# Patch stage: the row root ahead of the statistics on GpSimd, and two low weight pieces of DVE behind the last tile

**Profile.** One profiled execution on the slowest core, in us unless ns is written; L12 is line 12 of the kernel. 1 busy time (PEld: TensorE's weight loads), 2 busy tenths in 40 slices (PEclk: granted clock), 3 DMA queues, 4 the chain that ended last, 5 costly groups with the idle time before them and its releaser, 6 DMA issues.

```text
span 679.9 us, 16684 instructions
## 1 busy us (share of the span) xinstructions
PE 656.5 (97%) x6464; PEld 624.4 (92%) x6464; DVE 503.0 (74%) x1160; ACT 311.5 (46%) x686; POOL 249.3 (37%) x332
## 2 busy tenths in 40 slices
PE   8899999999999999999999988999999999999994
PEld 6788899999998999999999988999999999999994
DVE  6968877988987888888896985775757484757561
ACT  4564445545445454454554464543525252625330
POOL 8864010220401203102023346563545545354513
PEclk9899999999999999999999999999999999999998
DMA  8841000000000000000000322645344334343202
GB/s 276 260 102 34 1 2 19 8 16 16 19 19 1 20 19 20 18 2 19 19 18 16 108 66 53 182 119 136 97 90 115 80 103 96 100 93 93 31 9 23
DMA packets 33550, 42.83 MB, mean 63 GB/s; under 512 B 7607, under 2 KB 27097, under 8 KB 33487
## 3 DMA queue, kind: packets, MB, share of 16 engines
q1 hardware_dynamic: 20031, 27.72, 13.0%
q0 software_dynamic: 11280, 11.59, 9.6%
q10 hardware_dynamic: 2176, 2.64, 1.3%
HBM read 32.77 MB, written 10.25 MB: 63 GB/s over the span
## 4 chain that ended last, share of the span: by engine, by line
PE 69%; DVE 16%; issue 4%; DMA 3%; SPq 3%; POOL 2%; ACT 2%; POOLq 0%; DVEq 0%
PE pair L1735 11%; PE pair L1736 11%; PE pair L1737 11%; PE lone L1735 7%; PE lone L1737 6%; PE lone L1736 6%; PE pair L1849 4%; PE ct_ps L1859 4%; PE vt_ps L1836 3%; SPq L501 2%; PE lone L2064 2%; DVE vals L1271 2%; DVE zsum L1261 2%; DVE top L1252 2%; DVE expo L1255 2%
## 5 line engine op out<-in xcount | busy, mean ns | idle before, releaser
L898 POOL DMA_INDIRECT out<-yrow,held x48 | 75.1, 1566 | 98.2 <-DVE yrow L1687 89.9
L1135 ACT ACTIVATE act_f<-pair 128x384 f32<-128x384 f32 (+1 forms) x120 | 48.7, 455 | 73.8 <-PE pair L1737 73.8
L1735 PE MATMUL pair<-xe_hi,fc_hi 128*128 128x384 f32 (+1 forms) x256 | 82.0, 320 | 0.0
L1736 PE MATMUL pair<-xe_lo,fc_hi 128*128 128x384 f32 (+1 forms) x256 | 81.7, 319 | 0.0
L1737 PE MATMUL pair<-xe_hi,fc_lo 128*128 128x384 f32 (+1 forms) x256 | 81.6, 319 | 0.0
L968 ACT ACTIVATE expo<-expo 69x552 f32<-69x552 f32 x64 | 42.5, 664 | 59.2 <-DVE expo L1255 58.5
L954 ACT ACTIVATE qkv<-pair,bq_sb 128x276 f32<-128x276 f32 x97 | 47.2, 486 | 33.0 <-PE pair L1737 32.6
L954 ACT ACTIVATE qkv<-lone,bq_sb 128x276 f32<-128x276 f32 x95 | 46.1, 485 | 33.6 <-PE lone L1737 33.4
L879 POOL DMA_INDIRECT held<-token_rows,found_ix x45 | 53.4, 1186 | 21.7 <-issue 12.4
L1735 PE MATMUL pair<-xT_hi,wq_hi 128*128 128x276 f32 x194 | 59.8, 308 | 0.0
L1735 PE MATMUL lone<-xT_hi,wq_hi 128*128 128x276 f32 x190 | 58.5, 308 | 0.4 <-DVE z_row L1197 0.4
(11 more groups left out here) (298 smaller groups left out, 1986.8 us busy)
## 6 DMA issues: line engine op xcount, KB each, us to landing
raw_fc<-c_fc SPq DMA_DIRECT2D x8, 1024.0 KB, 5.8
raw_pj<-c_proj SPq DMA_DIRECT2D x8, 1024.0 KB, 6.2
raw<-w_qkv SPq DMA_DIRECT2D x6, 512.0 KB, 10.5
out<-h SPq DMA_DIRECT2D x8, 276.0 KB
token_rows<-sent POOLq DMA_DIRECT2D x7, 285.7 KB, 7.2
raw<-patches SPq DMA_DIRECT2D x3, 384.0 KB, 4.8
raw<-patches ACTq DMA_DIRECT2D x3, 384.0 KB, 7.3
raw<-w_l ACTq DMA_DIRECT2D x1, 1024.0 KB, 7.6
```

What stands on the lines that cost most here:

```text
L898: pool.indirect_dma_start(out, bass.IndirectOffsetOnAxis(ap=xg[p][0:n, t, D:D + 1].bitcast(U32), axis=0), yrow[p][0:n, t, :], None, bounds ...
L1135: gelu = act.activation(act_f[f % 2][:, a:b], pair[f % 2][:, h, 0:b - a], ACT.Gelu)
L1735: pe.matmul(dst, l_hi, r_hi, start=(first and n == 0), stop=False)
L1736: pe.matmul(dst, l_hi, r_lo, start=False, stop=False)
```

**Old kernel.**

| | us |
|---|---|
| time, median of 3 runs | 678.22 (678.21 to 679.4) |
| profiled execution, its own time | 681.78 |
| its span | 679.9 |
| TensorE busy | 656.5 (97%) |
| DVE busy | 503.0 (74%) |
| ScalarE busy | 311.5 (46%) |
| GpSimd busy | 249.3 (37%) |

**Reference program.**

```python
z = _layernorm(patches, ln1_g, ln1_b)
z = jnp.einsum('bnp,pe->bne', z, W_proj) + b_proj
z = _layernorm(z, ln2_g, ln2_b)
z = jnp.concatenate([cls, z], axis=1)
z = z + pos_emb
...
h = jnp.concatenate([h, txt], axis=1)
h = h + _L0_attn_ref(_layernorm(h, axis=-1), ...)   # 16 heads of 64
h = h + _L0_ffn_ref(_layernorm(h, axis=-1), ...)    # 8 experts, 2 per token, capacity 690
```

**Patch.** On GpSimd the row root of tile i goes in front of the statistics of tile i + 2. On DVE the low weight pieces 1 and 2 leave tiles 2 and 3: piece 1 goes behind the last tile, piece 2 behind the first maximum of the attention.

```diff
@@ GpSimd @@
             for i in range(PT):
+                root_rows(i)
                 if i + 2 < PT:
                     root_patches(i + 2)
-                root_rows(i)
                 if i >= 2 and i % 2 == 0:
                     scale_odd(i - 1)
@@ DVE @@
                 if i + 2 < PT:
                     norm_patches(i + 2)
-                if 1 <= i <= NOW:
-                    low_wq(i - 1)
+                if i == 1:
+                    low_wq(0)
                 if i == PT - 1:
                     low_xT(Step(0), 0)
                 norm_z(i)
...
+            low_wq(1)
             take_max(Step(0), 0)
+            low_wq(2)
```

**After the run.** The kernel needs nearly the same time, 0.42% more.

The change made the kernel slower: 682.43 us (median of 17 runs, 679.63 to 686.0) against 678.68 (677.61 to 683.3), a ratio of 1.0042 with a 95% interval of 1.0022 to 1.0062.

The account below looks back on a forecast made before the run. GpSimd, not TensorE, was taken to set the patch stage's pace. The terms, -0.7 us early but absorbed and +0.5 at the end with about as much on the row stores, gave 678.6 us, range 677.0 to 680.0.

Parts of the forecast that it names:

- GpSimd sets the pace, and the new order makes it idle for DVE's row of tile 1: Patch stage: GpSimd works almost without a gap from 18.68 us; statistics 3 now wait for tile 1's row, idling 1.2 us more.
- Shorter contention gives some 0.7 us back, so row 1 is scaled at about 25.5: GpSimd, patch stage: some 0.7 us of the added idling returns, so scaling of row 1 moves from 25.06 to about 25.5.
- The position add stays near 34.1, and an equal half microsecond lies on the chain of row stores: GpSimd's position add stays near 34.1 us; about as much as the end's +0.5 us lies on the chain of row stores.
- TensorE's projection of tile 5, project(5), starts 0.7 us earlier: TensorE, patch stage: project(5), which waited 1.30 us for ScalarE's row of tile 3, comes some 0.7 us earlier.
- At the end the statistics of tile 8 wait for row root 6, and about 0.5 us is left: Patch stage's end: TensorE's transpose of statistics 8 comes at about 42.4 instead of 41.62; about 0.5 us of delay is left.
- The moved pieces fit into gaps: DVE: the moved low weight pieces fall into its gaps before and after the first maximum and cost nothing.
- The way to a faster kernel that I named: Earlier row roots bring GpSimd's position add 1.5 us sooner; the 1.2 GHz stretch before it vanishes: 676.7 us; faster chance 0.13.
- the early 0.7 absorbed: Patch stage: the early gain of 0.7 us is absorbed because DVE's last tiles hang on the position add, near 34.1.

**Why the prediction was wrong.**

The main cause: with the row root of a tile ahead of the statistics of a later one, GpSimd scaled row 1 (the rows of tile 1) at 26.20 us in place of 25.06; the six stores that move row 1 into the sequence met a load of 1 MB (the weight `w_l`) on the DMA engines, and the position add (GpSimd's addition of the position embeddings to the first group of tokens), which waits for them, waited 1.88 us. DVE's work on that group, GpSimd's statistics of tile 7 and the end of the patch stage (the attention's first matmul on TensorE) followed, 3.77 us late. Scaling row 1 later in the otherwise old kernel, with the order of roots and statistics left alone, made a loss of at least that size: the add waited 3.05 us and the time was 1.0061 of before (1.0028 to 1.0094). And with the load issued one tile later in the changed kernel the add did not wait, and of the 3.67 us by which the stage was longer (counted from the DVE instruction that hands GpSimd the row of tile 1) 2.59 came back. Its time, 1.0016 of before (0.9989 to 1.0043), does not settle it; the traces do. The collision is also one of the kernel's bookkeeping: only the first of the six stores, issued 2.5 us ahead of the load (26.95 and 29.46), writes tokens of the first group, but the add waits for all six. Whether a wait for that one alone removes the loss was not run.

Point by point:

- *GpSimd sets the pace, and the new order makes it idle for DVE's row of tile 1.* Right: it waited 1.80 us there (1.20 before, for DVE's statistics of tile 3), and began its work on the tile 1.40 us later (20.08 in place of 18.68), where 1.2 was forecast.
- *Shorter contention gives some 0.7 us back, so row 1 is scaled at about 25.5.* Wrong in size: 26.20. From that beginning to the scaling of row 1 GpSimd took 6.12 us in place of 6.38, so 0.26 came back. Some contention only moved: DVE's 128x1 instruction that hands GpSimd the row of tile 2 (`z_rs`), 0.16 us in most tiles, took 1.04 beside GpSimd's low piece (22.45 to 23.74). GpSimd's own statistics of tile 4 stood still for 0.53 us (0.24 before); why is not shown. The Trainium skill, in "SBUF — State Buffer", section "SBUF: two separate sides", says that a DVE operation with two SBUF inputs and a GpSimd operation that reads SBUF lock each other out for the whole instruction; this trace agrees, since that instruction ends at 23.76, with GpSimd's piece.
- *The position add stays near 34.1, and an equal half microsecond lies on the chain of row stores.* This is the step that failed. GpSimd came to the add at 34.87, 0.75 late, but started it at 36.75. I had taken the delay of the stores to be that of the scaling. It was not one to one: the stores of row 1, early enough before to be through at 34.12, now landed only about when the load of `w_l` did. The early row 3 had moved that load from 30.19 to 29.46, but this was not needed: with only row 1 scaled later the load came at 30.23 and the add waited all the same. In the three traces where the add waited, it started 7.29 us (whole change), 6.75 (only GpSimd's order changed) and 7.01 (only row 1 scaled later) after that load was issued; the load took 6.1 to 6.6 us to land in them. The Trainium skill, in "DMA: Bandwidth & Descriptors", section "Issuing engines are not separate DMA queues", says that transfers started by different engines run on the same 16 DMA engines and interleave; the traces agree with it: stores from SyncE's queue landed about 5 us after their last issue beside a load from ScalarE's, and within 3.4 us without it.
- *TensorE's projection of tile 5, project(5), starts 0.7 us earlier.* Wrong: it started at 31.13 in place of 30.89. The row it had waited for was early, as forecast (29.45 in place of 30.19 on ScalarE), but the statistics of tile 5, now behind the root, ended only at 30.98, and TensorE waited 1.17 us for them. With DVE's pieces moved alone it did come 0.72 us earlier, and that gain was absorbed, as forecast: the stage was 0.47 us longer and not shorter.
- *At the end the statistics of tile 8 wait for row root 6, and about 0.5 us is left.* The mechanism was right: with the load out of the way TensorE waited 1.50 us for them, and the stage stayed 1.08 us longer than before, about twice the forecast; what share of it this wait has was not separated.
- *The moved pieces fit into gaps.* Right: alone they gave 1.0015 (0.9996 to 1.0035), and from the attention's first matmul to its first value transpose passed 6.19 us (6.18 before).
- *The clock.* The way to a faster kernel that I named had the stretch at 1.2 GHz vanish. It moved: behind a wait of 3.10 us for the statistics of tile 7 TensorE worked that tile at a granted clock of 0.50, the lower of its two levels, 4.65 us where tile 5 at the full level took 2.60, so the wait cost about 2 us more than itself. With the load later it waited 1.21 us there, and the clock stayed at the full level.
- *The sum.* From 678.22 us the terms give 678.7 (the early 0.7 absorbed, 0.5 at the end), or 679.2 with as much again on the row stores; 678.6 stood there. None of them is a price for stores that meet a load.

What the stage lost agrees with the times: 3.67 us more of stage for 0.42% (2.9 us), 3.52 for 0.54% (3.7), 1.08 for 0.16% (1.1), 4.81 for 0.61% (4.2), in the order of the whole change, GpSimd's order alone, the change with the load later, and row 1 scaled later alone; for the third the interval includes no loss. The spans of single executions agree too. In the kernel before and in all four experiments TensorE waits 2.4 or 2.5 us for the gather in the expert stage, so these five compare: the attention's first matmul came 1.00, 3.74, 2.28 and 4.82 us later than before, and the spans were 0.5, 4.1, 2.0 and 4.0 us longer (pieces alone, GpSimd's order alone, load later, row 1 scaled later).

What stays open: why the trace of the whole change alone lacks that gather wait of 2.5 us, and how often each kernel has it, is not known. Why the last row stores land with the end of the load and not in the middle of it was not separated further, and a later load was not tried with row 1 scaled late in the old order.

**What to carry to other kernels.**

When an instruction on a side engine feeds a store that another engine waits for, ask not only how much later the store is issued, but which transfers it will then share the DMA engines with: a delay of one microsecond can put it behind a load of seven. A reorder that lets one result out earlier also releases the loads issued behind that result; here the load came 0.73 us earlier, though the late stores alone were enough. Look also at what the waiting instruction truly needs: here one store of six. Before an early gain is called "absorbed", follow every input of the instruction that absorbs it, and look at how much margin the transfers among them have; a wait that the trace of before does not show has no price there.

**What the runs showed that I had not expected.**

- Six stores of at most 36 KB each in SBUF, issued up to 31.39 us, let their reader start at 36.75, over 5 us later, beside a load of 1 MB; without that load the reader, 3.4 us after the last issue (32.48 to 35.91), did not wait.
- A DVE operation on 128x1 took 0.16 us in most tiles or, beside a GpSimd operation on larger tiles, 1.04 (whole change) and 1.63 (only GpSimd's order changed); GpSimd's scaling of a row took 0.73 us, but 1.28 with only GpSimd's order changed and 1.18 with only row 1 scaled later.
- A gap of 3.10 us on TensorE was followed by 4.9 us at a granted clock of 0.50, one of 1.21 us by none. In the kernel before, gaps of 0.48 and 1.30 us with one transpose of 0.27 us between them were followed by 0.51 from 32 to 34 us.
